# Expert weights split around the last route, list ends closed four at a time, row loads issued by ScalarE

**Profile.** The page is one execution under the profiler, slowest core; times in us unless marked ns, Lnnn a source line. Parts: engine busy times, 40 slices in busy tenths (PEclk is TensorE's granted clock), DMA queues, the critical chain, the costliest instruction groups (busy, mean ns, idle before and its releaser), DMA issues. The chain is left out here.

```text
span 1589.3 us, 27481 instructions
## 1 busy us (share of the span) xinstructions
PE 1157.6 (73%) x7399; PEld 1044.6 (66%) x7400; DVE 1031.6 (65%) x2424; ACT 728.8 (46%) x1393; POOL 866.4 (55%) x935
## 2 busy tenths in 40 slices
PE   6799999999999999999781176777676777773000
PEld 5688887888877888888671176677666667763000
DVE  4778787888887877877726444445453544541699
ACT  3656676556675566765344143334344333442000
POOL 1523676766766667766536455555655556555000
PEclk9799999999999999999885588888888888786555
DMA  5000222211212212121253754445444454544998
GB/s 187 14 27 8 75 69 72 68 57 57 80 60 67 73 44 77 67 74 58 81 229 122 260 160 135 151 144 152 139 143 137 146 147 146 152 113 125 394 412 343
DMA packets 101645, 201.25 MB, mean 127 GB/s; under 512 B 16711, under 2 KB 49629, under 8 KB 100192
## 3 DMA queue, kind: packets, MB, share of 16 engines
q1 hardware_dynamic: 62944, 120.34, 23.8%
q0 software_dynamic: 27648, 67.70, 11.7%
q10 hardware_dynamic: 11008, 12.65, 2.2%
HBM read 105.28 MB, written 103.71 MB: 132 GB/s over the span
## 5 line engine op out<-in xcount | busy, mean ns | idle before, releaser
L1379 POOL DMA_INDIRECT expert_rows<-y,dest x320 | 318.5, 995 | 247.3 <-issue 214.6
L1129 POOL DMA_INDIRECT lists<-rows,slot x256 | 301.7, 1179 | 74.4 <-issue 70.6
L1294 PE MATMUL ps<-xt_hi,keys 128*128 128x256 f32 x640 | 182.2, 344 | 86.6 <-DVE h_lo L1363 76.2
L1294 PEld LDWEIGHTS ps<-xt_hi,keys 128*128 128x128 f32 x640 | 133.2, 229 | 99.0 <-issue 98.8
L1357 DVE TENSOR_TENSOR xt_lo<-ps,xt_hi 128x512 fp32r<-128x512 f32 x160 | 109.6, 685 | 115.7 <-ACT xt_hi L1323 91.4
L1334 ACT ACTIVATE y<-ps 128x512 f32<-128x512 f32 x160 | 97.9, 612 | 137.5 <-remote 101.0
L861 DVE TENSOR_TENSOR k_lo<-ksq,k_hi 128x512 fp32r<-128x512 f32 x128 | 100.7, 814 | 87.9 <-ACT k_hi L654 70.1
L1283 PE MATMUL ps<-consts,xr 128*128 128x128 f32 x640 | 117.5, 312 | 43.0 <-DMA xr<-lists 33.9
L1309 PE MATMUL ps<-experts_w,h_hi 128*128 x320 | 108.5, 339 | 53.5 <-ACT y L1334 40.6
L537 PE MATMUL ps<-wv_hi,k_hi 128*128 128x256 f32 x512 | 146.0, 285 | 0.0
L539 PE MATMUL ps<-wv_lo,k_hi 128*128 128x256 f32 x512 | 144.8, 283 | 0.0
(11 more groups left out here) (200 smaller groups left out, 3523.7 us busy)
## 6 DMA issues: line engine op xcount, KB each, us to landing
xr<-lists SPq DMA_DIRECT2D x160, 260.0 KB
ye<-expert_rows SPq DMA_DIRECT2D x32, 1024.0 KB, 20.9
x_sb<-in_x SPq DMA_DIRECT2D x16, 512.0 KB
residual<-xp SPq DMA_DIRECT2D x16, 512.0 KB, 4.6
experts_raw<-in_expert_in SPq DMA_DIRECT2D x8, 1024.0 KB, 22.7
resid<-residual SPq DMA_DIRECT2D x4, 2048.0 KB, 16.2
out_dram<-resid ACTq DMA_DIRECT2D x32, 256.0 KB, 8.1
lists<-zeros SPq DMA_DIRECT2D x25, 260.0 KB, 11.1
```

The lines of the kernel that those rows point to most:

```text
L1129: pool.indirect_dma_start(lists, bass.IndirectOffsetOnAxis(ap=slot[:, q, n:n + 1], axis=0), rows[:, q, n // TOPK, :], None).then_inc(scatt ...
L1294: mm = pe.matmul(ps[:, H + q % HBANKS, 0:BLOCK], keys[:, q, half, k * DE:(k + 1) * DE], m[:, q, k, :], start=n == 0, stop=n == 3 * KD - 1)
L1379: pool.indirect_dma_start(expert_rows, bass.IndirectOffsetOnAxis(ap=dest[:, r, s:s + 1], axis=0), y[:, r, s, :], None, bounds_check=OUT_RO ...
```

**Old kernel.**

| | us |
|---|---|
| median of 3 runs | 1586.47 (1577.17 to 1588.99) |
| profiled execution, its own time | 1591.11 |
| its span in the trace | 1589.3 |
| first row load of the expert phase | 904.3 |
| last SyncE issue of a list end | 897.8 |
| GpSimd scatters of the expert phase, 320 of them, busy | 318.5 (995 ns each) |
| TensorE busy, granted clock | 1157.6 (73%), 0.863 of full speed |

**Task.**

```python
x = x + rwkv_block(layernorm(x))          # time mix and channel mix, x is (8, 1024, 256), fp32
xt = layernorm(x).reshape(8192, 256)
gates = sigmoid(xt @ expert_sel.T)        # 32 experts
sel_val, sel_idx = top_k(gates, 4)
gate_full = zeros_like(gates).at[arange(N)[:, None], sel_idx].set(sel_val)
scores = relu(einsum('nd,edf->nef', xt, keys)) * gate_full[:, :, None]
x = x + einsum('nef,efv->nv', scores, values)   # 128 wide experts
```

**Modification.** In the last step of the mix ScalarE rounds parts 0 to 2 of the expert weights before the last normalization and 3 to 7 after it (0 to 4 and 5 to 7 before), and VectorE splits parts 0 to 2 before the last route and 3 to 7 after the plan. The fill loop, a register loop with one value read per list, is unrolled and reads four rows with one call. In the expert phase the row loads move from SyncE's queue to ScalarE's: the load of block i + 3 is issued after xt_hi of block i. Values are read from the plan one at a time in place of 4 (TensorE) or 8 (VectorE, SyncE) together. ScalarE's last ring is unrolled behind the loop.

```diff
@@ -56,6 +56,8 @@
 OUT_ROWS = N * TOPK
 W = KD * DE + D
 LOADS = 8
+SPLIT_FIRST = 3
+FILLS = 4
 RESID_PIECES = 4
 RESID_PIECE = N // P // RESID_PIECES
 PART = E // LOADS
@@ -321,10 +323,12 @@
     def fill(eng, first, end):
 
         eng.wait_ge(plan_counts, 1)
-        with eng.Fori(first, end) as e:
-            row = eng.value_load(fill_row[0:1, bass.ds(e, 1)], min_val=0, max_val=OVERFLOW - BLOCK)
-            eng.dma_start(lists[bass.ds(row, BLOCK), :].rearrange("(p s) c -> p (s c)", p=P),
-                          zeros[:]).then_inc(filled, 16)
+        for e in range(first, end, FILLS):
+            _, at = nc.values_load_multi_w_load_instructions(
+                fill_row[0:1, e:e + FILLS], engines=(eng.engine,), min_val=0, max_val=OVERFLOW - BLOCK)
+            for row in at:
+                eng.dma_start(lists[bass.ds(row, BLOCK), :].rearrange("(p s) c -> p (s c)", p=P),
+                              zeros[:]).then_inc(filled, 16)
         eng.wait_ge(filled, 16 * E)
 
     with nc.Block() as block:
@@ -664,12 +668,12 @@
 
                 relu(0)
                 relu(1)
+                if last:
+                    round_experts(0, SPLIT_FIRST)
                 if has_v:
                     landed(act, scattered, p, pair, 4, J * TOPK)
                     ln_apply(2, rows[:, p], xp[:, p], V, x3_ready)
                 square(0)
-                if last:
-                    round_experts(0, 5)
                 relu(2)
                 if has_t:
                     for m in range(KD):
@@ -717,7 +721,7 @@
                         act.wait_ge(folded, n + 1)
                         act.activation(hi[:], raw[:], ACT.Copy).then_inc(split_hi, 1)
                 if last:
-                    round_experts(5, LOADS)
+                    round_experts(SPLIT_FIRST, LOADS)
 
             def round_experts(first, end):
                 act.wait_ge(val_ready, NT)
@@ -852,7 +856,7 @@
                         dve.scalar_tensor_tensor(num[:, m, :], ps[:, VAL + m, :], bias_t[:, 6 + m:7 + m],
                                                  den[:, m, :], ALU.add, ALU.mult).then_inc(ev_ready, 1)
                 if isinstance(t, int) and V == NT - 1:
-                    split_experts(0, 4)
+                    split_experts(0, SPLIT_FIRST)
 
                 def k_rest(m):
                     if has_u:
@@ -1068,7 +1072,7 @@
             place_summed = sem("place_summed")
             run(dve, step)
             make_plan()
-            split_experts(4, LOADS)
+            split_experts(SPLIT_FIRST, LOADS)
 
         @block.gpsimd
         def _(pool):
@@ -1194,6 +1198,7 @@
     SLOTS = RING // 2
     H_LAG, Y_LAG = 2, 4
     HBANKS, YBANKS = 2, 2
+    LOAD_LEAD = SLOTS - 1
     keys = sb("keys", [P, SLOTS, 2, KD * DE], F32R)
 
     xr = sb("xr", [P, SLOTS, SUB, ROW])
@@ -1211,21 +1216,24 @@
      dest_ready) = (sem(n) for n in ("xt_done keys_ready h_done y_done xhi_ready x_ready hhi_ready "
                                      "h_ready ycopy_ready mark_ready dest_ready").split())
 
-    def loop(eng, step, drain=0):
+    def loop(eng, step, drain=0, last_apart=False):
 
         for i in range(RING):
             step(i, i, 0)
-        with eng.Fori(1, NBLOCKS // RING) as ring:
+        rings = NBLOCKS // RING - last_apart
+        with eng.Fori(1, rings) as ring:
             for r in range(RING):
                 step(RING * ring + r, r, ring)
-        for i in range(NBLOCKS, NBLOCKS + drain):
+        for i in range(RING * rings, NBLOCKS + drain):
             step(i, i % RING, i // RING)
 
-    def values_of(eng, table, first, n, top):
-
-        _, values = nc.values_load_multi_w_load_instructions(
-            table[0:1, bass.ds(first, n)], engines=(eng.engine,), min_val=0, max_val=top)
-        return values
+    def expert_of(eng, block):
+
+        return eng.value_load(plan_expert[0:1, bass.ds(block, 1)], min_val=0, max_val=E - 1)
+
+    def row_of(eng, block):
+
+        return eng.value_load(plan_row[0:1, bass.ds(block, 1)], min_val=0, max_val=LIST_ROWS - BLOCK)
 
     def enters(i):
 
@@ -1252,18 +1260,6 @@
     with nc.Block() as block:
         @block.sync
         def _(sp):
-            rows = [None] * RING
-
-            def step(i, r, ring):
-
-                if r == 0:
-                    rows[:] = values_of(sp, plan_row, i, RING, LIST_ROWS - BLOCK)
-                after(sp, xt_done, i - SLOTS + 1)
-                after(sp, mark_ready, i - SLOTS + 1)
-                sp.dma_start(xr[:, r % SLOTS], lists[bass.ds(rows[r], BLOCK), :].rearrange("(p s) c -> p s c", p=P)
-                             ).then_inc(rows_loaded[r % SLOTS], 16)
-
-            loop(sp, step)
             sp.wait_ge(y_done, NBLOCKS)
             for n in range(RESID_PIECES):
                 groups = slice(n * RESID_PIECE, (n + 1) * RESID_PIECE)
@@ -1272,8 +1268,6 @@
 
         @block.tensor
         def _(pe):
-            expert = [None] * SLOTS
-
             def step(i, r, ring):
                 if enters(i):
                     pe.wait_ge(rows_loaded[r % SLOTS], 16 * (2 * ring + r // SLOTS + 1))
@@ -1298,11 +1292,10 @@
                     mm.then_inc(h_done, 1)
                 if lagging(i, Y_LAG):
                     b, q = i - Y_LAG, (r - Y_LAG) % SLOTS
-                    if q == 0:
-                        expert[:] = values_of(pe, plan_expert, b, SLOTS, E - 1)
+                    e = expert_of(pe, b)
                     pe.wait_ge(h_ready, b + 1)
                     after(pe, ycopy_ready, b - YBANKS + 1)
-                    v_hi, v_lo = (w[:, h, bass.ds(expert[q], 1), KD * DE:].rearrange("p a w -> p (a w)") for h in (0, 1))
+                    v_hi, v_lo = (w[:, h, bass.ds(e, 1), KD * DE:].rearrange("p a w -> p (a w)") for h in (0, 1))
                     for s in range(SUB):
                         cols = ps[:, Y + q % YBANKS, s * D:(s + 1) * D]
                         c = slice(s * P, (s + 1) * P)
@@ -1315,6 +1308,15 @@
 
         @block.scalar
         def _(act):
+            def load(q, row):
+
+                act.dma_start(xr[:, q], lists[bass.ds(row, BLOCK), :].rearrange("(p s) c -> p s c", p=P)
+                              ).then_inc(rows_loaded[q], 16)
+
+            def loads(i):
+
+                return not isinstance(i, int) or i + LOAD_LEAD < NBLOCKS
+
             def step(i, r, ring):
                 if enters(i):
                     q = r % SLOTS
@@ -1322,6 +1324,10 @@
                     after(act, h_done, i - SLOTS + 1)
                     act.activation(xt_hi[:, q].rearrange("p k b -> p (k b)"), ps[:, XT + q, :],
                                    ACT.Copy).then_inc(xhi_ready, 1)
+                    if loads(i):
+                        row = row_of(act, i + LOAD_LEAD)
+                        after(act, mark_ready, i)
+                        load((r + LOAD_LEAD) % SLOTS, row)
                 if lagging(i, H_LAG):
                     b, q = i - H_LAG, (r - H_LAG) % SLOTS
                     act.wait_ge(h_done, b + 1)
@@ -1334,17 +1340,22 @@
                     act.activation(y[:, q].rearrange("p s d -> p (s d)"), ps[:, Y + q % YBANKS, :],
                                    ACT.Copy).then_inc(ycopy_ready, 1)
 
-            loop(act, step, drain=Y_LAG)
+            for n in range(LOAD_LEAD):
+                load(n, row_of(act, n))
+            loop(act, step, drain=Y_LAG, last_apart=True)
 
         @block.vector
         def _(dve):
-            expert = [None] * RING
+            expert = {}
+
+            def load_expert(i, r):
+                expert[r] = expert_of(dve, i)
 
             def step(i, r, ring):
                 if enters(i):
                     q = r % SLOTS
                     if r == 0:
-                        expert[:] = values_of(dve, plan_expert, i, RING, E - 1)
+                        load_expert(i, r)
                     after(dve, h_done, i - SLOTS + 1)
                     dve.tensor_copy(keys[:, q], w[:, :, bass.ds(expert[r], 1), 0:KD * DE].rearrange(
                         "p h a w -> p (h a) w").bitcast(F32)).then_inc(keys_ready, 1)
@@ -1357,6 +1368,8 @@
                     dve.tensor_tensor(xt_lo[:, q].rearrange("p k b -> p (k b)"), ps[:, XT + q, :],
                                       xt_hi[:, q].rearrange("p k b -> p (k b)").bitcast(F32),
                                       ALU.subtract).then_inc(x_ready, 1)
+                    if r < RING - 1:
+                        load_expert(i + 1, r + 1)
                 if lagging(i, H_LAG):
                     b, q = i - H_LAG, (r - H_LAG) % SLOTS
                     dve.wait_ge(hhi_ready, b + 1)
```

**Outcome.** The edit hardly moved the run time (+0.31%).

The changed kernel took 1588.85 us (median of 42 runs, 1583.35 to 1597.83), the kernel before 1584.97 us in 42 runs beside it (1577.17 to 1591.49). The ratio is 1.0031, 95% interval 1.0020 to 1.0042: slower by 0.3%, about 5 us. The profiled execution has a span of 1589.6 us, against 1589.3 us before, with the same mean granted clock, 0.863 of full speed.

The account below looks back on a forecast made before the run. ScalarE, VectorE and GpSimd were taken to bound the drain, GpSimd's scatters or whatever starves them the expert loop. Mix 6 to 7 us and row load 1 to 2, written 8 to 9 off 1586: 1577 us, range 1545 to 1605.

Parts of the forecast that it names:

- fit into the idle time: Drain of the mix: three parts of the rounding fit into ScalarE's 16.62 us idle time, the other five follow the logits.
- the logits and the route come 8 us earlier: Drain of the mix: with three parts rounded in ScalarE's idle time, logits and route should come about 8 us earlier.
- the last 16 scatters move up by about 4 us: Drain of the mix: GpSimd can't use the whole gain; its last 16 scatters end near 891 us instead of 895.
- the list ends no longer end last: End of the mix: list ends, begun 8 us earlier and reading four rows at a time, no longer end last.
- One row load in place of eight gives 1 to 2 us: Ahead of the first expert block: one row load in place of eight gives 1 to 2 us more.
- The forecast's parts: The mix ends 6 to 7 us sooner; the single row load ahead of the first block gives 1 to 2 us.
- No clear change in the loop: Expert loop: no clear change expected; reads are spread, not removed, and what holds ScalarE isn't shown.
- The forecast's test, whether the added work fits: Expert loop: ScalarE's added 1.1 us a block fits, with three blocks of about 1.6 us in a 10.4 us cycle.
- The forecast's way to the other side: Expert loop: register read and issue between xt_hi and h_hi add 0.2 us a block, for 1610 us; slower by over 1%: 0.22.

**Why the prediction was wrong.**

The change made the kernel slower by 0.31% (1.0020 to 1.0042), about 5 us, where 8 to 9 us of gain were forecast and the range of 1545 to 1605 us held the time. Both parts lose: the mix edits alone gave +0.26% (0.12 to 0.39), the expert edits alone +0.30% (0.15 to 0.46).

The two losses don't add up to the whole, 0.56% against 0.31%, so each part's size is known only to some 2 us. Of the 13 to 14 us between forecast and result, about 10 lie ahead of the first block of the expert loop: it was to come 8 to 9 us sooner and came 1.2 us later.

**The main cause is in the drain, and it is a collision that the forecast did not look for.** The step that failed is the overlap: three parts of the rounding "fit into the idle time" of ScalarE, at no price elsewhere. Moving the rounding of three weight parts into ScalarE's idle time also moved their low-half splits on VectorE, each 2.2 us long, to the moment at which GpSimd computes the normalization of the last tile. GpSimd's ln_a went from 0.19 to 2.07 us, minus_mean from 0.19 to 2.12, rs from 1.04 to 3.09: shift_n, the last of the four, was written 5.8 us later, counted from the start of VectorE's last pair of th_c products, just ahead of the edited part (called the th_c product below). ScalarE's idle time was not free time of the drain; it was the wait for that very shift_n. With one wait that keeps the splits behind the norm the three instructions took 0.20, 0.19 and 1.04 us, the expert loop began 9.5 us sooner than in the changed kernel, counted the same way, and the time was at 0.9987 of the kernel before (0.9970 to 1.0004) in place of 1.0031. The places in the lists came 11.0 us sooner than in the changed kernel: 5.9 us of that are the norm, 5.1 us the counts of TensorE told of below, whose delay has no known cause. The page "SBUF — State Buffer" of the Trainium skill says in its Terms that VectorE and GpSimd share a pair of ports that one of them holds for a whole instruction while the other is blocked; the 2.07 and 2.12 us beside splits of 2.2 us agree.

**The step "the logits and the route come 8 us earlier" was mis-sized.** The exponential came 1.5 us sooner, 20.8 in place of 22.2 us after the th_c product. Nearly 8 us were there to be had: with the splits held back it came 7.3 us sooner than in the kernel before.

**The step "the last 16 scatters move up by about 4 us" failed.** They ended 3.5 us later, 63.5 in place of 60.0 us after the th_c product. With the splits held back they ended 4.7 us sooner, so the forecast's 4 us had the limit of GpSimd right and the collision wrong. The sum of the 3.5 us: the mask came 1.5 us sooner; the counts of TensorE, which VectorE adds next, were taken 6.15 us after the mask in place of 2.08 us, so the places came 2.5 us later; and five splits in place of four fell beside the last 16 scatters, where each makes a scatter take 1.90 us in place of 0.96, so that row grew by 1.0 us. The late counts show in the semaphore's own record: it changed 5.51 us after the drawn end of the matmul, against 1.44 us before and 0.37 us with the splits held back. What holds them stays open.

**The step "the list ends no longer end last" was right and worth nothing.** SyncE issued them in 23 us in place of 31. With the expert phase of before, the first row load followed the end of the last scatter by 9.5 us both with the old fill loop and with the new one.

**"One row load in place of eight gives 1 to 2 us" was right in kind**: with the expert edits alone the first block began 2.7 us sooner, and with the single reads of TensorE and VectorE alone it did not. The forecast's parts, 6 to 7 and 1 to 2 us, make 7 to 9; it wrote 8 to 9.

**"No clear change in the loop" was somewhat too good, and the reason stays open.** By difference what follows the first mark lost some 7 us with the expert edits alone, 6 us with the splits held back, and under 4 us in the changed kernel; the two profiles of the main comparison show 1.5 us (555.1 in place of 553.6 us from the first mark to the last scatter). Whether the single reads, the row loads on ScalarE or the granted clock take it isn't settled: the reads alone gave 1.0019 (0.9997 to 1.0041), and the kernels with single reads ran at a granted clock 0.003 to 0.008 lower. This loss is also why the 8.3 us that the drain gave with the splits held back came out as 2 us.

The forecast's test, whether the added work fits, was passed: the register read and the issue take ScalarE about 0.9 us a block (1.1 were forecast), and a block has 3.5 us. But ScalarE waits there for TensorE's completions. They often come in bursts, in the stretch read here six within 0.4 us, 1.2 us after a row of GpSimd's scatters had ended (39 of the 71 long gaps in the completions end so, 29 in the middle of a row). A row also ends where the results of the last burst are used up, so this coincidence alone doesn't tell which of the two sets the other; the form with fewer scatters shows that the gaps go with them. The 544 us from the first scatter of the loop to the last are 319 us of scatters, 81 us of 0.3 us steps between them and 144 us of pauses (changed kernel 545: 320, 81 and 144). With one scatter a block in place of two, half of the rows left unstored, the gaps of over 2.5 us fell from 71 to 6, and the loop from first mark to last scatter took 338 us in place of 554. In that form the expert edits do what they were made for: the changed kernel's loop took 313 us, the whole 1365.2 us against 1388.8 us (one run each). In the full kernel the scatters, and the waits that go with them, pace the loop, and the gain doesn't show. The forecast's way to the other side, 0.2 us more a block for 1610 us, lay outside its own range and did not come.

**What to carry to other kernels.**

Before work is moved into an engine's idle time, ask what that engine waits for, and list what the moved work drags along on other engines; here a dependent VectorE split landed on the GpSimd instructions that were the wait. Count from a common instruction near the edit when two traces are compared, not from the start of the span: the changed kernel's profile was 2.5 us ahead before the edit began. Where one engine's pace sets a loop, edits of the others can be tried in a form of the kernel with less of the pacing work: that showed 24 us of hidden gain, which a full run could not. The gain is one of that form alone, and doesn't say what the full kernel will do.

**What the hardware showed.**

- The drawn end of a matmul can be far from its completion. In the expert loop the completion semaphores changed in the median 2.4 to 2.9 us after the drawn end, counting for each product the next recorded change (some are missing, so this is an upper figure), and 6.5 us in a single one (h, drawn to end at 1210.62 us, changed at 1217.14, the changes taken in order); in four of the five fp32r projections of the mix the median was 0.01 us, in the product with wv 0.53 us. The page "Perfetto Trace Analysis" of the Trainium skill says under "Tensor Engine Instruction" that the end is estimated from the size of the instruction and that the semaphore follows once PSUM has acknowledged the writes; this trace agrees that the drawn end is not the completion, and shows that the gap can be microseconds; whether PSUM's acknowledgement is what takes them, no run shows. The waits marked "remote" that were looked at here were such gaps.
- Rows of six to eight scatters back to back went with gaps of 5 us on average in TensorE's completions; with single scatters, 0.9 us between them in the median, 6 gaps of at most 3.1 us were left. TensorE, busy 94% of a stretch of 240 us in place of 72%, was granted 1.00 of 2.4 GHz there in place of 0.83 on average. The link is loose: in the full loop 29 of 71 gaps ended in the middle of a row, and in the drain counts passed within 1.0 us amid a row of scatters in one kernel and took 6.15 us in another. No run here shows the mechanism.
- A VectorE fp32 split of 128x2048 takes 2.2 us and adds 0.94 us to a scatter of 0.96 us that runs beside it.
